# One graph layer (two SAGE layers, linear attention, feed-forward) on one core: output projection and feed-forward merged into one stage, biases and x added in layer two

## The chip, the cores and the metric

The kernel runs on 1 core of one Trainium2 chip. The metric is the device time in microseconds of one execution. TensorE is called PE, VectorE DVE, ScalarE ACT, GpSimd POOL and SyncE SP, as in the profile.

## The reference

1250 nodes with 1024 features, 20000 edges, all in float32. Two SAGE layers ("layer one", "layer two") and a linear attention read the normalised x; their sum goes through a feed-forward with quantised inputs, weights and hidden values:

```python
xn = layernorm(x)
x  = x + gnn(xn) + (attention(xn) @ w_out + b_out)
# gnn, layer two:  h @ W_self1 + mean(h over edges) @ W_neigh1 + b1
x  = x + ffn(layernorm(x))
# ffn:  h = act_quant(x) @ weight_quant(w1).T        1024 -> 512
#       h = silu(depthwise_conv1d(h) + conv_b)        over 3 neighbouring nodes
#       out = act_quant(h) @ weight_quant(w2).T       512 -> 1024
# act_quant: one scale a row, 127 / max|x|, rounded and clipped to [-128, 127]
```

## The kernel before

Nodes are cut into NT = 10 tiles of M = 125 rows, features into KC = 8 chunks of 128 (P). A float32 matrix product is made exact by `exact_product` (L127 to L135): each operand is split into a high and a low part, and each chunk takes three matmuls (hi x hi L132, hi x lo L133, lo x hi L134). Splitting a weight panel of 256 columns is a copy on ACT (hi) and a subtraction on DVE (lo).

The stages run one after the other, with a barrier and cleared semaphores between them: `stage_nodes`, `stage_sage0` (layer one), `stage_attention` (writes its output turned, as oT_hi and oT_lo, to DRAM), `stage_sage1` (layer two), `stage_mix` (output projection), `stage_ffn` (feed-forward). Within a stage each engine has its own instruction list and waits on semaphores; there is no planner, the order on each engine is as written.

`stage_sage1` runs over 4 panels of 256 output columns (`step(j)`). For each it makes the dense product with W_neigh for all tiles (ps_p), then for each tile the dense product with W_self (ps_s) and the aggregation with the adjacency (ps_a, L1665 and L1667). ACT scales the aggregate by one over the degree (`mean`, L1604), DVE adds it to ps_s (`mid`, L1632), SP stores mid to DRAM (L1579). mean and mid are double buffered; PE waits for the mid of two tiles back.

`stage_mix` loads the four panels of w_out at its start (L1725), splits them (ACT L1780, DVE L1805), and then for each tile loads o (the turned attention output, L1728 and L1729), mid and x, adds x and the biases to mid on POOL (L1772, L1774), and makes 48 products of 512 columns. DVE adds the projection to the base (L1822), takes statistics (L1825), and runs a chain of small and wide instructions (L1829 to L1849) for the layer norm, the largest value and the int8-like codes. ACT gives the square root (L1784). PE turns the codes (L1867), ACT copies them to qT (L1788). SP stores x1 to DRAM.

`stage_ffn` reloads x1, spreads the steps of the rows over partitions (PE L1955, ACT L2017), and makes the first dense product for all nodes (PE L1966) with the scaling (DVE L2078), the convolution (ACT L2025, DVE L2085 and L2087) and silu (ACT L2013). Then for each tile: turn (PE L1976), scale (DVE L2100 to L2105), steps (ACT L2033), codes (DVE L2111, L2112), turn (PE L1983), copy (ACT L2045), second dense (PE L1992), result: first half on DVE (L2118), second half on ACT (L2039) and POOL (L2058), and the store by SP (`spread_dma`, L108 and L109).

## Time and profile before

| | us |
|---|---|
| runs shown, median (lowest to highest) | 1591.71 (1588.37 to 1594.96) |
| profiled execution | 1585.47 |
| its span, first to last instruction | 1583.6 |
| mean granted PE clock | 0.963 |
| PE busy | 1435.7 |
| DVE busy | 737.3 |
| ACT busy | 554.4 |
| POOL busy | 357.0 |

Times in the profile count from the first instruction. A PE row's duration is that of one matmul through the array; matmuls overlap, so the pace is the distance between starts. PEld is the load of a matmul's stationary side. The granted clock is a share of 2.4 GHz, at 0.50 it is 1.2 GHz. In a timeline row the bracket is the engine's idle time before the instruction and what ended it. DMA-issuing instructions appear as SPq.

### The profile page before, as it was taken

What the parts mean: (1) busy time and instruction counts of PE and PEld (TensorE: products, weight loads), DVE (VectorE), ACT (ScalarE), POOL (GpSimd) and SP (SyncE); (2) the same over time, 40 slices, a digit from 0 to 9 for tenths busy, and PEclk for the clock granted to TensorE, in tenths of its full rate; (3) what the DMA queues carried; (4) which work ended last, traced back from release to release, by engine and by line L of the source; (5) the groups of instructions that cost most, each with busy time, mean ns of one, the idle gap of its engine ahead of it and who ended that gap; (6) DMA issues with size and microseconds to landing.
All of it is one profiled execution on the core that took longest, in us unless ns stands there. A gap on an engine that the chain in (4) does not pass through costs nothing. (4 is left out here: it accounts for less than half of the span.)

```text
span 1583.6 us, 25363 instructions
## 1 busy us (share of the span) xinstructions
PE 1435.7 (91%) x9720; PEld 1350.3 (85%) x9720; DVE 737.3 (47%) x1437; ACT 554.4 (35%) x1241; POOL 357.0 (23%) x381
## 2 busy tenths in 40 slices
PE   5899899999999799999999999499999999589676
PEld 4688899999998699999999998499999999467543
DVE  7667333131412355765765665320202010289866
ACT  2358512121311255665665666220202010200143
POOL 0001000000000348458557545200000000243203
PEclk9899999999999799999999999699999999799879
DMA  8231342232322602202202204680101000988454
GB/s 225 35 90 30 129 139 93 76 102 76 110 69 82 162 8 76 63 27 76 63 27 77 63 20 185 197 175 29 57 25 60 23 8 24 284 225 214 114 131 130
DMA packets 142255, 150.51 MB, mean 95 GB/s; under 512 B 42645, under 2 KB 125605, under 8 KB 141779
## 3 DMA queue, kind: packets, MB, share of 16 engines
q1 hardware_dynamic: 140400, 144.11, 32.0%
q0 software_dynamic: 1760, 5.12, 1.2%
q8 instruction: 61, 1.00, 0.3%
q14 instruction: 34, 0.28, 0.1%
HBM read 99.89 MB, written 49.31 MB: 94 GB/s over the span
## 5 line engine op out<-in xcount | busy, mean ns | idle before, releaser
L1213 ACT ACTIVATE att_feat<-att_ps_z,att_neg_max 125x256 f32<-125x256 f32 x320 | 133.6, 479 | 148.3 <-DVE att_neg_max L1317 68.7
L1317 DVE TENSOR_REDUCE att_neg_max<-att_ps_z 125x2 f32<-125x512 f32 x160 | 103.4, 683 | 55.3 <-PE att_ps_z L1425 54.5
L1166 POOL TENSOR_TENSOR att_k_lo<-att_feat,att_k_hi 125x512 fp32r<-125x512 f32 x80 | 108.5, 1357 | 6.4
L132 PE MATMUL sage_ps_p<-sage_wn_hi,turned_hi 128*125 128x256 f32 x320 | 90.9, 284 | 18.9 <-DVE sage_wn_lo L1616 18.9
L1632 DVE TENSOR_TENSOR sage_mid<-sage_ps_s,sage_mean 125x256 f32<-125x256 f32 x40 | 17.0, 425 | 176.4 <-ACT sage_mean L1604 174.9
L1665 PE MATMUL sage_ps_a<-sage_p_hi,sage_adj 125*125 125x256 f32 x400 | 96.4, 281 | 0.0
L1667 PE MATMUL sage_ps_a<-sage_p_lo,sage_adj 125*125 125x256 f32 x400 | 96.3, 281 | 0.0
L132 PE MATMUL sage_ps_p<-graph_wide_hi,turned_hi 128*125 128x256 f32 x320 | 90.8, 284 | 4.3 <-PEq L92 2.8
L133 PE MATMUL sage_ps_p<-sage_wn_lo,turned_hi 128*125 128x256 f32 x320 | 90.7, 284 | 0.0
L1156 POOL CAST att_v_hi<-att_raw_v 125x1280 fp32r<-125x1280 f32 x8 | 10.1, 1257 | 357.7 <-DMA att_raw_v<-v 351.8
L134 PE MATMUL sage_ps_p<-sage_wn_hi,turned_lo 128*125 128x256 f32 x320 | 90.5, 283 | 0.0
L133 PE MATMUL sage_ps_p<-graph_wide_lo,turned_hi 128*125 128x256 f32 x320 | 90.5, 283 | 0.0
L134 PE MATMUL sage_ps_p<-graph_wide_hi,turned_lo 128*125 128x256 f32 x320 | 90.4, 282 | 0.0
L132 PE MATMUL sage_ps_s<-sage_ws_hi,turned_hi 128*125 128x256 f32 x320 | 90.0, 281 | 0.0
L134 PE MATMUL sage_ps_s<-sage_ws_hi,turned_lo 128*125 128x256 f32 x320 | 89.9, 281 | 0.0
L133 PE MATMUL sage_ps_s<-sage_ws_lo,turned_hi 128*125 128x256 f32 x320 | 89.8, 281 | 0.0
L132 PE MATMUL mix_ps_x<-mix_w_hi,mix_o_hi 128*125 128x512 f32 x160 | 65.8, 412 | 24.2 <-DVE mix_w_lo L1805 18.9
L1410 PE MATMUL att_ps_g<-turned_hi,att_wk_hi 128*128 128x418 f32 (+1 forms) x192 | 71.9, 375 | 14.2 <-DVE att_wk_lo L1306 14.2
L990 PE MATMUL sage_ps_n<-graph_adj,sage_p_lo 125*128 125x418 f32 (+1 forms) x240 | 84.5, 352 | 0.0
L988 PE MATMUL sage_ps_n<-graph_adj,sage_p_hi 125*128 125x418 f32 (+1 forms) x240 | 84.4, 352 | 0.0
L1767 POOL TENSOR_TENSOR mix_bias<-mix_bias 128x1024 f32<-128x1024 f32 x1 | 2.4, 2382 | 360.7 <-DMA mix_bias<-in_L_mix_b_out 360.7
L1604 ACT ACTIVATE sage_mean<-sage_ps_a,all_inv_col 125x256 f32<-125x256 f32 x40 | 19.0, 475 | 179.8 <-PE sage_ps_a L1667 179.8
(273 smaller groups left out, 4561.8 us busy)
## 6 DMA issues: line engine op xcount, KB each, us to landing
sage_raw_f<-in_L_ffn_w SPq DMA_DIRECT2D x16, 512.0 KB, 4.0
adj_dram<-graph_adj SPq DMA_DIRECT2D x1, 5468.8 KB
sage_adj<-adj_dram SPq DMA_DIRECT2D x5, 1093.8 KB
att_raw_v<-v SPq DMA_DIRECT2D x8, 625.0 KB
oT_hi<-att_att_hi SPq DMA_DIRECT2D x40, 125.0 KB, 1.8
oT_lo<-att_att_lo SPq DMA_DIRECT2D x40, 125.0 KB, 2.0
turned_hi<-hT_hi SPq DMA_DIRECT2D x8, 625.0 KB
turned_lo<-hT_lo SPq DMA_DIRECT2D x8, 625.0 KB
```

What stands on the lines that cost most here:

```text
L132: pe.matmul(out, lh, rh, start=first, stop=False)
L133: pe.matmul(out, lh, rl, start=False, stop=False)
L134: last = pe.matmul(out, ll, rh, start=False, stop=final)
L988: pe.matmul(ps_n[t][:, 0:WIDTH[t]], p_hi[0:M, a, at], adj[0:M, a, cols(t)], start=(a == 0), stop=False)
L990: last = pe.matmul(ps_n[t][:, 0:WIDTH[t]], p_lo[0:M, a, at], adj[0:M, a, cols(t)], start=False, stop=(a == NT - 1))
L1166: nc.gpsimd.tensor_tensor(k_lo[0:M, t % 2, :], feat[0:M, t % 2, :], k_hi[0:M, t % 2, :].bitcast(F32), ALU.subtract).then_inc(k_ready, 1)
L1213: last = nc.scalar.activation(feat[0:M, t % 2, h * NF:(h + 1) * NF], ps_z[t % 2][0:M, h * NF:(h + 1) * NF], ACT.Exp, bias=neg_max[0:M, t % ...
L1317: nc.vector.tensor_reduce(neg_max[0:M, t % 2, :], ps_z[t % 2][0:M, :].rearrange("p (h f) -> p h f", h=2), AX_X, ALU.max, negate=True).then ...
L1410: pe.matmul(out, w_hi[n][:, k, :], xT_hi[:, k, cols(t)], start=(k == 0), stop=False)
L1604: nc.scalar.activation(mean[0:M, t % 2, :], ps_a[t % 2][0:M, 0:PW], ACT.Copy, scale=inv_col[0:M, t:t + 1]).then_inc(mean_ready, 1)
L1665: pe.matmul(ps_a[t % 2][0:M, 0:PW], adj[0:M, a, tile(t)], p_hi[0:M, a, :], start=(a == 0), stop=False)
L1667: last = pe.matmul(ps_a[t % 2][0:M, 0:PW], adj[0:M, a, tile(t)], p_lo[0:M, a, :], start=False, stop=(a == NT - 1))
```

## The change

`stage_mix` and `stage_ffn` become one `stage_tail`, with the order of each engine written out tile by tile. x1 stays in SBUF for all tiles, so it is neither stored to DRAM nor reloaded. The feed-forward works on pairs of tiles (250 columns) behind the projection: for an odd tile t the first dense product of the pair g = (t-3)/2 stands between the two halves of the tile's projection, and turns and second dense products of earlier tiles stand after them. Its buffers shrink to a pair's width; silu is written back into h; the codes of both quantisations are turned in one PSUM bank pair (ps_t), and some of the last tiles' turned activations go to the projection's banks ps_x0 and ps_x1 (`S_BANK`). The rounding step of the first quantisation moves from DVE to ACT (`quant`). ACT loads its tables with `fetch` ahead of use, alternating between square root and silu. The projection's matmuls read two panels of 256 columns each instead of 512 neighbouring ones. POOL loads the fourth panel of w_out and the feed-forward's weights, makes the sum of the second half of the result for tiles 0 to 7, and stores tiles 0 to 4; SP stores the others. For the last two tiles DVE makes both halves.

`stage_sage1` takes over the sum of the biases (POOL), loads x panel by panel, and adds it and the bias to mean before mid is made (two more DVE instructions a tile and panel). In its last panel it loads three of the four w_out panels, splits the first two, and loads the o tiles 0 and 1; for these it reuses adjacency and weight space as it becomes free, so the adjacency is laid out by pairs of tiles.

```diff
--- before
+++ after
-def stage_sage1(nc, space, w_neigh, w_self, hT_hi, hT_lo, adj_dram, inv_col, mid_dram, raw_n):
+def stage_sage1(nc, space, w_neigh, w_self, b_graph, b_out, x, w_out, hT_hi, hT_lo, adj_dram, inv_col, mid_dram, raw, w_hi, w_lo, adj,
+                oT_hi_dram, oT_lo_dram, out_hi, out_lo, out_raw, o_first):
...
-        adj = space.sb("adj", [P, NT, N], F32R)
-        raw = {"n": raw_n, "s": space.sb("raw_s", [P, KC, PW], F32)}
-        w_hi = {n: space.sb(f"w{n}_hi", [P, KC, PW], F32R) for n in "ns"}
-        w_lo = {n: space.sb(f"w{n}_lo", [P, KC, PW], F32R) for n in "ns"}
...
+            for v, to in ((b_graph, bias), (b_out, bias2)):
+                sp.dma_start(to[:, :], v.rearrange("(a n) -> a n", a=1).to_broadcast([P, D])).then_inc(bias_in, 16)
+            for t in range(2):
+                load_base(t, 0)
             for i in range(PAIRS):
                 at = slice(2 * i * M, 2 * (i + 1) * M)
-                spread_dma(sp, adj[:, :, at].bitcast(F32), adj_dram[:, :, at], adj_in[i])
+                spread_dma(sp, adj[:, i, :, :].bitcast(F32), adj_dram[:, :, at], adj_in[i])
...
+                else:
+                    sp.wait_ge(w_ready["n"], NPAN)
+                    sp.dma_start(out_raw[0][:, :, :], panel(w_out, 0, PW)).then_inc(out_in[0], 16)
                 for t in range(NT):
+                    if last and t == 3:
+                        sp.wait_ge(out_hi_ready, 1)
+                        sp.wait_ge(out_ready, 1)
+                        load_o(1)
+                    if last and t == 4:
+                        sp.wait_ge(agg_done, j * NT + 4)
+                        sp.dma_start(out_raw[1][:, :, :], panel(w_out, 1, PW)).then_inc(out_in[1], 16)
+                    if last and t == 6:
+                        sp.wait_ge(agg_done, j * NT + 6)
+                        sp.dma_start(out_raw[2][:, :, :], panel(w_out, 2, PW)).then_inc(out_in[2], 16)
+                    if last and t == 8:
+                        sp.wait_ge(agg_done, j * NT + 8)
+                        load_o(0)
                     sp.wait_ge(mid_ready, j * NT + (t + 3))
                     sp.dma_start(mid_dram[tile(t), ds(j * PW, PW)], mid[0:M, t % 2, :]).then_inc(mid_out[t % 2], 16)
+                    if t + 2 < NT:
+                        load_base(t + 2, j)
+                    elif not last:
+                        load_base(t + 2 - NT, j + 1)
...
+            sp.wait_ge(o_in, 64)
+            sp.wait_ge(out_in[2], 16)
+
+        @block.gpsimd
+        def _(pool):
+            pool.wait_ge(bias_in, 32)
+            nc.gpsimd.tensor_tensor(bias[:, :], bias[:, :], bias2[:, :], ALU.add).then_inc(bias_ready, 1)
...
+                    if last and t in SPLIT_AFTER:
+                        i = SPLIT_AFTER.index(t)
+                        act.wait_ge(out_in[i], 16)
+                        if i == 0:
+                            act.wait_ge(p_done, NPAN * NT)
+                        nc.scalar.copy(out_hi[:, i, :, :], out_raw[i][:, :, :]).then_inc(out_hi_ready, 1)
...
+                    dve.wait_ge(base_in[t % 2], j * (16 * NT // 2) + 16 * (t // 2 + 1))
+                    nc.vector.tensor_tensor(x_in[0:M, t % 2, :], x_in[0:M, t % 2, :], bias[0:M, ds(j * PW, PW)],
+                                            ALU.add).then_inc(base_ready, 1)
+                    dve.wait_ge(base_ready, j * NT + (t + 1))
+                    dve.wait_ge(mean_ready, j * NT + (t + 1))
+                    nc.vector.tensor_tensor(mean[0:M, t % 2, :], mean[0:M, t % 2, :], x_in[0:M, t % 2, :],
+                                            ALU.add).then_inc(sum_ready, 1)
+                    dve.wait_ge(sum_ready, j * NT + (t + 1))
...
-def stage_mix(nc, space, w_out, b_graph, b_out, x, oT_hi_dram, oT_lo_dram, mid_dram, ident_b, x1_dram, qT, unit_x,
...
-def stage_ffn(nc, space, conv_w, conv_b, x1_dram, out, ident, ident_b, w1T, w2T, unit_w, qT, unit_x):
...
+def stage_tail(nc, codes, between, rest, w_out, mid_dram, oT_hi_dram, oT_lo_dram, conv_w, conv_b, w1T_dram, w2T_dram, out,
...
+            for t in range(3):
+                load_mid(t)
+            for t in range(2, NT):
+                sp.wait_ge(x_done, place[t - 2, 1] + 1)
+                load_o(t)
+                if t + 1 < NT:
+                    load_mid(t + 1)
+            for u in range(OWN, NT):
+                sp.wait_ge(res_ready, u + 1)
+                if u < ALONE:
+                    sp.wait_ge(added, u + 1)
+                spread_dma(sp, out[tile(u), :], x1[:, u, :], res_out[1])
+            sp.wait_ge(res_out[0], 32 * OWN)
+            sp.wait_ge(res_out[1], 32 * (NT - OWN))
...
+            pool.dma_start(raw3[:, :, :], panel(w_out, 3, PW)).then_inc(raw_in, 16)
+            pool.dma_start(w1T[:, :, :], w1T_dram).then_inc(f_in, 16)
+            pool.dma_start(w2T[:, :, :], w2T_dram).then_inc(f_in, 16)
...
+            for u in range(ALONE):
+                pool.wait_ge(part_ready, u + 1)
+                nc.gpsimd.tensor_tensor(x1[0:M, u, BANK:D], res[0:M, u % 2, :], x1[0:M, u, BANK:D],
+                                        ALU.add).then_inc(added, 1)
+                if u < OWN:
+                    pool.wait_ge(added, u + 1)
+                    pool.wait_ge(res_ready, u + 1)
+                    spread_dma(pool, out[tile(u), :], x1[:, u, :], res_out[0])
...
+            def product(t, i):
+                n = place[t, i]
+                if i == 0 and t >= 2:
+                    pe.wait_ge(o_in[t % 2], 32 * (t // 2))
+                if i == 1 and t == 0:
+                    pe.wait_ge(w_ready, 2)
+                if n >= 2:
+                    pe.wait_ge(x_added, n - 1)
+                at = slice(2 * i, 2 * i + 2)
+                exact_product(pe, ps_x[n % 2][0:M, :].rearrange("p (a n) -> p a n", n=PW),
+                              [(o[t % 2][:, 0, k, :], o[t % 2][:, 1, k, :], w_hi[:, at, k, :], w_lo[:, at, k, :])
+                               for k in range(KC)]).then_inc(x_done, 1)
+
...
+            def first_dense(g):
+                a, b = GROUPS_T[g]
+                if g == 0:
+                    pe.wait_ge(f_in, 32)
+                pe.wait_ge(kept, b)
+                for c in range(HC):
+                    if c == 1:
+                        pe.wait_ge(row_ready, g + 1)
+                    if HC * g + c >= 2:
+                        pe.wait_ge(h_ready, HC * g + c - 1)
                     for k in range(KC):
+                        last = pe.matmul(ps_h[c % 2][:, 0:(b - a) * M], w1T[:, k, c * P:(c + 1) * P],
+                                         qT[:, k, g % 2, 0:(b - a) * M], start=(k == 0), stop=(k == KC - 1))
                     last.then_inc(h_done, 1)
...
+            def turn_s(u):
+                pe.wait_ge(s_ready, HC * (whose(u) + 1))
+                if u in (5, 6):
+                    pe.wait_ge(x_added, len(UNITS))
+                elif u:
+                    pe.wait_ge(y2_ready, S_FREE[u] if u in S_FREE else u)
                 for c in range(HC):
+                    last = pe.transpose(bank_s(u)[0:M, c * P:(c + 1) * P], h[:, c, tile(u)], ident[:, :])
                 last.then_inc(s_turned, 1)
...
+            product(0, 0)
+            product(1, 0)
+            product(0, 1)
+            product(1, 1)
+            product(2, 0)
+            turn(0, 0)
+            product(2, 1)
+            turn(1, 0)
+            for t in range(3, NT):
+                product(t, 0)
+                if t % 2:
+                    g = (t - 3) // 2
+                    spread_steps(g)
+                    first_dense(g)
+                    product(t, 1)
+                    if g >= 1:
+                        turn_code(2 * g - 2, t - 2)
+                    if g >= 2:
+                        second_dense(2 * g - 3)
+                    turn(t - 1, max(2 * g - 1, 0))
+                else:
+                    g = (t - 4) // 2
+                    if g >= 1:
+                        turn_s(2 * g - 1)
+                        second_dense(2 * g - 2)
+                    product(t, 1)
+                    if g >= 1:
+                        turn_code(2 * g - 1, t - 2)
+                    turn_s(2 * g)
+                    turn(t - 1, 2 * g)
+            turn_s(5)
+            second_dense(4)
+            turn_s(6)
+            turn(LAST_T, 5)
+            spread_steps(NG - 1)
+            turn_code(5, LAST_T)
+            first_dense(NG - 1)
+            second_dense(5)
+            turn_s(7)
+            turn_code(6, LAST_T)
+            turn_s(8)
+            second_dense(6)
+            turn_s(9)
+            for u in (7, 8, 9):
+                turn_code(u, LAST_T)
+                second_dense(u)
...
+            def quant(t):
+                act.wait_ge(var_ready, t + 1)
+                nc.scalar.activation(norm_x[0:M, t, 3:4], norm_x[0:M, t, 2:3], ACT.Sqrt).then_inc(root_ready, 1)
+                act.wait_ge(scaled, t + 1)
+                nc.scalar.activation(y[0:M, :], y[0:M, :], ACT.Copy, bias=ROUND,
+                                     scale=norm_x[0:M, t, 7:8]).then_inc(q_ready, 1)
...
+            for t in range(3, NT):
+                if t % 2:
+                    g = (t - 3) // 2
+                    row(g)
+                    convolve(g)
+                    fetch(ACT.Sqrt)
+                    if g >= 1:
+                        keep_code(2 * g - 2)
+                    keep(t - 1)
+                    quant(t)
+                    if g >= 2:
+                        second_half(2 * g - 3)
+                    if t == LAST_T:
+                        fetch(ACT.Silu)
+                else:
+                    g = (t - 4) // 2
+                    if g >= 1:
+                        steps(2 * g - 1)
+                        second_half(2 * g - 2)
+                        keep_code(2 * g - 1)
+                    keep(t - 1)
+                    quant(t)
+                    steps(2 * g)
+                    fetch(ACT.Silu)
...
+            def hidden(g):
+                scale_h(g, 0)
+                scale_h(g, 1)
+                for c in range(HC):
+                    convolve(g, c)
+                    if c + 2 < HC:
+                        scale_h(g, c + 2)
...
+            for t in range(3, NT):
+                if t % 2:
+                    g = (t - 3) // 2
+                    if g >= 1:
+                        codes2(2 * g - 2)
+                    add(t, 0)
+                    hidden(g)
+                    if g >= 2:
+                        first_half(2 * g - 4)
+                    add(t, 1)
+                    norm(t)
+                    if t == LAST_T:
+                        scale(5)
+                    codes_of(t)
+                    if g >= 2:
+                        first_half(2 * g - 3)
+                else:
+                    g = (t - 4) // 2
+                    add(t, 0)
+                    if g >= 1:
+                        scale(2 * g - 1)
+                        codes2(2 * g - 1)
+                    add(t, 1)
+                    norm(t)
+                    scale(2 * g)
+                    codes_of(t)
+            codes2(5)
+            scale(6)
+            first_half(4)
+            hidden(NG - 1)
+            codes2(6)
+            first_half(5)
+            scale(7)
+            scale(8)
+            codes2(7)
+            first_half(6)
+            scale(9)
+            codes2(8)
+            first_half(7)
+            codes2(9)
+            both_halves(8)
+            both_halves(9)
```

## Rows read from the trace of the kernel before

**Rows 1.** Busy time by stretch, from the windows view; PEclk is the granted clock.

```profile
core 0: us, PE busy (x) PEld busy (x) DVE busy (x) ACT busy (x) POOL busy (x), PEclk, DMA share, GB/s
1044.00:1346.00 302.00, 301.63 (x2550) 301.42 (x2549) 45.79 (x80) 42.18 (x80) 0.00 (x0) 1.00 0.15 42
1363.00:1492.00 129.00, 120.20 (x544) 94.24 (x544) 102.82 (x183) 14.95 (x20) 50.73 (x21) 0.96 0.82 223
1492.00:1536.00 44.00, 25.21 (x137) 16.07 (x138) 28.52 (x52) 17.32 (x23) 0.00 (x0) 0.75 0.56 129
1536.00:1584.00 48.00, 30.57 (x157) 18.62 (x156) 32.79 (x80) 18.23 (x31) 12.70 (x10) 0.89 0.35 108
```

**Rows 2.** PE timeline in the projection: start, duration, engine, line.

```profile
1439.69 0.39 PE L132 MATMUL mix_ps_x<-mix_w_hi,mix_o_hi 128*125 128x512 f32 x1
...
1442.49 0.61 PE L1867 MATMUL mix_ps_t<-all_ident_b,mix_code 125*128 125x125 bf16 x8
1442.91 0.48 PE L132 MATMUL mix_ps_x<-mix_w_hi,mix_o_hi 128*125 128x512 f32 x1
```

**Rows 3.** DVE timeline, tile 9 of the projection.

```profile
1493.25 0.67 DVE L1822 TENSOR_TENSOR mix_x<-mix_ps_x,mix_mid 125x512 f32<-125x512 f32 x1
...
1499.29 0.74 DVE L1846 TENSOR_SCALAR mix_y<-mix_y,mix_big 125x1024 f32<-125x1024 f32 x1
...
1500.80 0.69 DVE L1849 TENSOR_SCALAR mix_code<-mix_y 125x1024 bf16<-125x1024 f32 x1
```

**Rows 4.** One DVE instruction and the POOL addition beside it.

```profile
1448.61 2.06 DVE L1837 TENSOR_TENSOR mix_rs<-mix_rs 125x1 f32<-125x1 f32 x1
...
1448.26 2.40 POOL L1774 TENSOR_TENSOR mix_mid<-mix_mid,mix_bias 125x1024 f32<-125x1024 f32 x1
```

**Rows 5.** PE's waits and cold products in the projection; SP's issue of an o tile.

```profile
1362.87 0.76 PE L132 MATMUL mix_ps_x<-mix_w_hi,mix_o_hi 128*125 128x512 f32 x1 [17.24 <-DVE mix_w_lo L1805]
...
1372.41 0.50 PE L132 MATMUL mix_ps_x<-mix_w_hi,mix_o_hi 128*125 128x512 f32 x1 [1.63 <-DVE mix_w_lo L1805]
...
1394.62 0.79 PE L132 MATMUL mix_ps_x<-mix_w_hi,mix_o_hi 128*125 128x512 f32 x1 [5.23 <-DMA mix_o_lo<-oT_lo]
1395.20 0.63 PE L133 MATMUL mix_ps_x<-mix_w_lo,mix_o_hi 128*125 128x512 f32 x1
1395.63 0.63 PE L134 MATMUL mix_ps_x<-mix_w_hi,mix_o_lo 128*125 128x512 f32 x1
...
1386.74 0.94 SPq L1728 DMA_DIRECT2D mix_o_hi<-oT_hi  x1
```

**Rows 6.** Groups of instructions from 1345 on: count, busy us, mean ns, idle before.

```profile
L1805 DVE TENSOR_TENSOR mix_w_lo<-mix_raw,mix_w_hi 128x2048 fp32r<-128x2048 f32 x4 | 9.2, 2292 | 16.5 <-ACT mix_w_hi L1780 16.5
...
L1788 ACT COPY codes_qT<-mix_ps_t 128x1000 bf16 x8 | 8.0, 1001 | 58.1 <-PE mix_ps_t L1867 58.1
...
L1780 ACT CAST mix_w_hi<-mix_raw 128x2048 fp32r<-128x2048 f32 x4 | 7.6, 1904 | 16.3 <-DMA mix_raw<-in_L_mix_w_out 16.3
...
L2085 DVE SCALAR_TENSOR_TENSOR ffn_mixed<-ffn_h,ffn_cw,ffn_mixed 128x625 f32<-128x625 f32 x8 | 6.9, 863 | 0.0
```

**Rows 7.** PE timeline in the feed-forward, at full clock.

```profile
1523.21 4.40 PE L1966 MATMUL ffn_ps_h<-codes_qT,codes_w1T 128*128 128x418 bf16 x24 [0.33 <-DVE ffn_h L2078]
...
1559.46 0.66 PE L1976 MATMUL ffn_ps_s<-all_ident,ffn_s 128*125 128x128 f32 x4
1560.29 1.94 PE L1992 MATMUL ffn_ps_h<-codes_w2T,ffn_codeT 128*125 128x512 bf16 x8 [0.17 <-ACT ffn_codeT L2045]
```

**Rows 8.** Layer two's last DVE addition, SP's next DMA, the kernel's last addition.

```profile
1346.23 0.42 DVE L1632 TENSOR_TENSOR sage_mid<-sage_ps_s,sage_mean 125x256 f32<-125x256 f32 x1 [4.78 <-ACT sage_mean L1604]
...
1350.26 1.05 SPq L1725 DMA_DIRECT2D mix_raw<-in_L_mix_w_out  x2
...
1578.08 1.26 POOL L2058 TENSOR_TENSOR ffn_res<-ffn_res,ffn_x 125x512 f32<-125x512 f32 x1 [0.92 <-ACT ffn_res L2039]
```

**Rows 9.** ACT timeline: a table load.

```profile
1520.24 1.28 ACT L2013 ACT_TABLE_LOAD   x1
```

More of the change, by code:

```diff
@@ new lines, in convolve, with steps @@
+            def convolve(g):
+                middle(g, 0)
+                middle(g, 1)
+                for c in range(HC):
+                    silu(g, c)
+                    if c + 2 < HC:
+                        middle(g, c + 2)
+            def steps(u):
+                act.wait_ge(scale_ready, u + 1)
+                if u >= 2:
+                    act.wait_ge(code2_ready, u - 1)
+                nc.scalar.activation(y2[0:M, u % 2, :], bank_s(u)[0:M, :], ACT.Copy, bias=ROUND,
+                                     scale=unit[0:M, u, 2:3]).then_inc(y2_ready, 1)
@@ L2179, in program @@
[L2179 removed]
+    late = Space(nc, "late", later.at)
+    w1_hi, w1_lo = {"n": late.sb("wn_hi", [P, KC, PW], F32R)}, {}
+    adj1 = late.sb("adj", [P, PAIRS, NT, 2 * M], F32R)
+    w1_lo["n"] = late.sb("wn_lo", [P, KC, PW], F32R)
+    w1_raw = {"n": next_raw, "s": late.sb("raw_s", [P, KC, PW], F32)}
+    w1_hi["s"], w1_lo["s"] = late.sb("ws_hi", [P, KC, PW], F32R), late.sb("ws_lo", [P, KC, PW], F32R)
@@ new lines, in program @@
+    o_kept = [o_wide[:, 1 - b, 0:2 * KC * M].rearrange("p (i k n) -> p i k n", i=2, k=KC) for b in range(2)]
+    stage_sage1(nc, Space(nc, "sage1", late.at), W_neigh1, W_self1, b1, b_out, x, w_out, xT_hi, xT_lo, adj_dram, inv_col, mid,
+                w1_raw, w1_hi, w1_lo, adj1, oT_hi, oT_lo, out_hi, out_lo, (next_raw, out_raw1, out_raw2), o_kept)
+    codes, between, rest = (Space(nc, f"tail{i}", at) for i, at in enumerate((small.at, late.place["wn_hi"] + 4 * D * KC + 8 * KC * M, late.at)))
@@ L2182 @@
+    stage_tail(nc, codes, between, rest, w_out, mid, oT_hi, oT_lo, ffn_conv_w, ffn_conv_b, w1T_dram, w2T_dram, out,
+               ident, ident_b, unit_w, out_hi, out_lo, out_raw2, o_kept)
 INPUTS = ["x", "L0_gnn_W_self0", "L0_gnn_W_neigh0", "L0_gnn_b0", "L0_gnn_W_self1", "L0_gnn_W_neigh1",
```

668 lines of the change are left out of this document (298 added, 370 removed).

## The prediction

> **What bounds the kernel now.** I first cut the span by stage (the windows view). Layer two runs to 1346 with PE busy for 301.6 of 302 us at full clock [rows 1]. So layer two has no room on PE, and much on DVE, ACT and the DMA engines (share 0.15). Then come 17.24 us with no PE work at all [rows 5], 129 us of output projection, 44 and 48 us of mostly feed-forward with PE busy for 25 and 31 of them [rows 1]. The change is about these last 238 us.
>
> Next, the PE timeline inside the projection [rows 2]: twelve products are issued between 1439.69 and 1442.49, which is 0.233 us each, and the eight transposes of a tile take the 0.42 to 1442.91. One tile (48 products) is 11.2 + 0.4 = 11.6 us. The projection is therefore bound by PE there, and its floor is 480 x 0.233 = 111.7 us. At the granted half clock a product takes 0.43 (1395.20 to 1395.63 [rows 5]). On DVE a tile takes 8.24 us from the second half's addition at 1493.25 to the end of its codes at 1501.49 [rows 3], and about 9.6 with the first half's sum and statistics (two more of 0.67). With POOL at work beside it single DVE instructions stretch: one on a single column per partition takes 2.06 us and ends when POOL's addition ends [rows 4]. In the feed-forward neither engine is full: DVE, ACT and PE wait for one another in turn.
>
> **The part before the merged stage.** Layer two gets 80 DVE additions (base and sum, at most the 0.42 of the present one), 40 loads of x, two bias loads, one POOL addition, and in its last pass the split of two of the four w_out panels (ACT 1.90, DVE 2.29 [rows 6]), three w_out panels and four o loads. DVE sat idle for 4.78 us before each of its additions there [rows 8], and a tile lasts 5.2, so the additions and each split fit under a tile; some 11 MB more of DMA over 330 us fit a share of 0.15. SP now waits for the split and for finished aggregations ahead of the last `mid` stores; those stores are double buffered and a tile apart, so I cost that at nothing. If that cover fails, one late `mid` holds the next PE tile: bound 0 to 5 us. The one visible addition is the last tile's sum, 0.4 us. The old stage went from the last addition (1346.65) to its first DMA at 1350.26 in 3.6 us [rows 8]; the new stage's first product waits for nothing else, as its weights and tiles are there. So it starts at S = 1350.7 instead of 1362.9 [rows 5]: 12.2 us gained. The barrier's idle lowers the clock as now: about eleven products at 0.43 cost 2.1.
>
> **The merged stage, on PE.** Beside the products each pair of tiles brings: two spreads of steps (0.3), 32 matmuls of 250 columns for the first dense (24 of 418 take 4.2 [rows 7], so 0.105 each, 3.4), per tile four turns of `h` (0.83, from 1559.46 to 1560.29 [rows 7]), four of codes (0.23, half of the eight's 0.42 and a little), and eight for the second dense, 1.75 at full clock (1.94 with the last one's tail [rows 7]).
>
> The order is written out, so I follow it. A unit (t,i) is the 24 products of tile t and column half i, 24 x 0.233 = 5.6 us. Until unit (3,1) is done: eight units = 44.7, cold clock 2.1, turns 0.8, spread and first dense 3.7. Tile 2's o can only load once (0,1) is done, 5.6 us ahead of its use; before, PE got its tile 7.9 us after the load was issued [rows 5]: 2.3 us of waiting. w_out's last two panels are split meanwhile: table load 1.3, then ACT, DVE, ACT, DVE 1.9 + 2.3 + 1.9 + 2.3 = 9.7 plus hand-overs, below the 13.3 that PE needs for its first two units; this hides unless POOL's load of the fourth panel takes over 7 us. DVE reaches (3,0) late: its chain of three tiles makes PE wait 2.2 for `h`. Sum 55.8.
>
> Each later pair, counted from one odd tile's second unit to the next: PE work is four units 22.4, dense and spreads 3.7, turns 1.6, which is 27.7 for the pair 3 to 5; one more turn of `h` (0.8), the codes (0.46) and one second dense (1.75) make 30.7 for 5 to 7; another second dense 32.5 for 7 to 9. DVE waits come on top. For the pair 7 to 9, with 0 at the end of (7,1): PE codes, second dense of tile 1, turn of 6 to 2.4, unit (8,0) to 8.0, turns of `h` to 8.8. Then it needs the result of tile 1 from DVE. That stands behind the norm and codes of tile 7: 8.2 [rows 3], plus 1.4 because ACT does the copy of the turned tile 6 (1.0 [rows 6]) ahead of the root, plus 0.9 for the POOL addition that runs beside the codes [rows 4], plus 0.75 for the result itself (a sum of 512 columns out of PSUM takes 0.67 [rows 3], and a hand-over): 11.3. PE waits 2.5. Second dense and (8,1) to 18.7, small turns and (9,0) to 25.7, first two chunks of the dense to 27.7. DVE has tile 8 to 28.5 and then 0.9 codes, 1.4 for (9,0), 0.4 for `h` (one pass over 250 columns, an estimate from the 0.47 of the convolution below): 31.2. PE waits 3.5, then 1.7 and 5.6: 38.5. By the same count the pairs 3 to 5 and 5 to 7 take 30.7 and 34.3. The last unit (9,1) ends at S + 55.8 + 30.7 + 34.3 + 38.6 = S + 159.4.
>
> Moving the rounding step to ACT saves DVE 0.74 and makes it wait some 1.2 (1024 elements against the 1000 of the copy, 1.0 [rows 6]); dropping two small links saves 0.4: together nothing, and 8.2 holds. The old POOL additions of 2.4 us each, two a tile, are gone; the bound on what POOL's new ones still block is 0 to 1.3 a tile (one takes 1.26 [rows 8]); I take 0.9 a pair on the path, as the other falls where DVE has slack.
>
> **The end.** From S + 159.4: norm and codes of tile 9 with the root behind the copy 9.9, result of tile 3, codes of 5, scale of 6 and result of 4 to 15.4, first `h` at 16.5; convolution of four chunks (250 columns, about 0.47 each where 625 take 0.87 [rows 6], with ACT between) to 22.2; silu, turns, then scale, codes, dense and result of tiles 6 to 9 interleaved, to 36.9. PE pauses over 5 us there and comes back at half clock; I add 3: 40. The present kernel goes from its last addition's end (1579.34) to 1583.6: 4.3 [rows 8]. What goes with the old seam (the round trip of x1 through DRAM on SP's queue, a barrier, the wide first dense alone) is in this count, as nothing of the old timeline is kept. The final tiles' stores stand on SP, those of tiles 0 to 4 on POOL behind the addition of their tile; the next addition is two tiles' results away, so I cost both queues at nothing. Bounds of this part: 30, if nothing waits, to 55, if each of the last six tiles costs a tenth of the present closing 48 us [rows 1] behind 26 for the parts up to silu.
>
> Sum: 1350.7 + 159.4 + 40 + 4.3 = **1554.4** against the span of 1583.6, 29.2 less. The profiled execution took 1585.5; the median of the three runs shown is 1591.7, so I forecast 1562.5 for the median.
>
> ACT gets some ten table loads where there were two, each 1.28 in the trace [rows 9]. They stand after work that waits anyway, so the sum has them at zero. The Trainium skill, "ScalarE: Activation LUTs", section "What ACT_TABLE_LOAD costs", gives a switch about 2.66 us with the drain behind it; by that the sum would be some 2 us longer (an estimate), as the load before `h` would end just after `h` comes. The row shows only the 1.28 [rows 9].
>
> **Rivals.** (A) the forecast, 0.55. (B) PE bounds the merged stage: DVE's chain proves short enough, and the waits of 2.2 + 3.0 + 3.6 + 6.1 = 14.9 vanish: 1548. For it: DVE at 9.6 a tile beside 16 of PE. Against: it gets about six more of feed-forward, and both queues are in order. 0.17. (C) The clock: before 1394.62 PE waited 5.23 us [rows 5], and products behind it went at half clock. If each of the eight pauses on the path, two a pair, sends the clock down and costs 2.1, the median is 1579. Against: my pauses are 2 to 3.6 us; the one of 1.63 before 1372.41 began with a product of 0.50, where cold ones began with 0.76 and 0.79 [rows 5]. 0.15.
> By the Trainium skill, "TensorE: Matmul & The Clock Gate", section "HAM oscillation — how this bites in real kernels", bursts broken by waits start cold again and again, so that rule stands with C; the trace agrees for the wait of 5.23 us.
> (D) The change doesn't overlap what it says: the written order lets the feed-forward of six tiles slide behind the last product, the end takes 65 instead of 40: 1588, no difference. 0.07. (E) Slower: the merged stage mixes many short matmuls and waits, and the clock stays at 1.2 GHz for long stretches. Each product at half clock costs 0.194 more; from 37 us over my forecast, 190 of the 480 cold, the kernel is slower by over 0.5% (1600 and more). For it: the 44 us from 1492 on have a granted clock of 0.75 [rows 1]. Against: the last 48 us, as broken up, had 0.89 and the projection 0.96. 0.06.
>
> **Numbers.** Within 0.5% (8 us) a measurement can't tell this kernel from no change. The range takes B's 1548 less the unknown bounds (1544) to C's 1579 and the longer end (1582), leaving out D, E and some of the tails, 0.2 in all. Faster 0.87, same 0.07, slower 0.06.
>
> **What would show it.** The first product about 5 us after the last aggregation, at half clock; a wait of 2 to 3 us for the o tile of tile 2; products at 0.233; about 38 us between the ends of (7,1) and (9,1), with PE waiting once for DVE's result and once for `h`; small POOL stretches on DVE; the last product near 1510, and 40 to 45 us behind it. Wrong if layer two's PE is no longer full, if the clock over the merged stage is under 0.9, or if the pair takes 33 (B) or over 43.

## The result and the profile after

The changed kernel takes 1575.89 us (median of 5 runs, 1572.94 to 1582.07), the kernel before 1589.62 beside it (1586.66 to 1594.96): ratio 0.9927, 95% interval 0.9909 to 0.9945. It is 13.7 us faster, where 29.2 were forecast: the direction and the range (1544 to 1582) held, the size did not. The profiled execution took 1578.88 us with a span of 1577.1; the forecast for that span was 1554.4. So 22.7 us are to be found.

The windows view of the changed kernel, with layer two's first stretch, layer two, and three stretches of the merged stage:

```profile
core 0: us, PE busy (x) PEld busy (x) DVE busy (x) ACT busy (x) POOL busy (x), PEclk, DMA share, GB/s
1022.00:1050.00 28.00, 26.75 (x204) 26.76 (x205) 6.71 (x10) 4.79 (x9) 2.39 (x1) 0.87 1.12 216
1044.00:1346.00 302.00, 291.88 (x2450) 291.67 (x2449) 76.19 (x153) 44.90 (x80) 0.00 (x0) 0.98 0.28 74
1400.00:1480.00 80.00, 72.31 (x395) 57.15 (x394) 55.93 (x132) 30.63 (x49) 1.49 (x1) 1.00 0.39 104
1480.00:1520.00 40.00, 34.67 (x184) 26.49 (x183) 26.90 (x63) 15.97 (x26) 4.73 (x6) 0.96 0.19 52
1520.00:1577.00 57.00, 35.77 (x213) 25.07 (x211) 38.63 (x87) 26.50 (x46) 9.67 (x11) 0.86 0.23 73
```

Layer two's window, 301.63 us of PE before [rows 1], has 291.88 now at a clock of 0.98. "Layer two's PE is no longer full" was one of the forecast's own signs of being wrong. From 1400 to 1480 the merged stage is what was forecast: PE at 72.31 of 80 us, at full clock through its short waits. The view of waits for PE, from layer two on (us in all, times, longest):

```profile
PE tail_ps_o L1966 <- DVE tail_x L2230: 11.6, 2, 8.6
PE sage_ps_s L132 <- DVE sage_mid L1700: 10.1, 1, 10.1
PE tail_ps_h L1934 <- ACT tail_step_row L2047: 6.1, 4, 2.0
PE tail_ps_x L132 <- PEq L92: 5.2, 1, 5.2
PE tail_ps_x L132 <- DVE tail_x L2162: 3.7, 2, 3.5
PE tail_ps_h L1934 <- DVE tail_h L2194: 2.9, 4, 0.8
```

Two large ones were not in the forecast: 10.1 us in layer two and 3.5 early in the merged stage. The timelines of SP, ACT, DVE and PE around the first one (an SP row's duration is the time that the issue took):

```profile
1019.99 1.95 SPq L1589 DMA_DIRECT2D sage_bias<-in_L_mix_b_out  x1
...
1022.74 0.65 SPq L108 DMA_DIRECT2D late_adj<-adj_dram  x1
...
1049.40 5.84 SPq L109 DMA_DIRECT2D late_adj<-adj_dram  x1
1055.63 0.72 SPq L1576 DMA_DIRECT2D later_next_raw<-in_L_gnn_W_neigh  x1
...
1069.48 1.90 ACT L1642 CAST late_wn_hi<-later_next_raw 128x2048 fp32r<-128x2048 f32 x1 [14.61 <-DMA later_next_raw<-in_L_gnn_W_neigh]
...
1071.41 2.29 DVE L1675 TENSOR_TENSOR late_wn_lo<-later_next_raw,late_wn_hi 128x2048 fp32r<-128x2048 f32 x1 [16.08 <-ACT late_wn_hi L1642]
...
1074.53 0.42 DVE L1700 TENSOR_TENSOR sage_mid<-sage_ps_s,sage_mean 125x256 f32<-125x256 f32 x1
...
1075.01 0.58 PE L132 MATMUL sage_ps_s<-late_ws_hi,turned_hi 128*125 128x256 f32 x1 [10.12 <-DVE sage_mid L1700]
```

Read it upwards. PE waits for the first tile's `mid`. In DVE's order that stands behind the split of the second W_neigh panel, and so does `mean` in ACT's; the panel's load is the last of the queue that begins with biases, x tiles and five pairs of `adj`. In the trace of the kernel before, the same split began in time:

```profile
1043.77 0.43 SPq L1564 DMA_DIRECT2D later_next_raw<-in_L_gnn_W_neigh  x1
...
1057.21 1.91 ACT L1591 CAST sage_wn_hi<-later_next_raw 128x2048 fp32r<-128x2048 f32 x1 [4.55 <-DMA later_next_raw<-in_L_gnn_W_neigh]
```

ACT already waited 4.55 us for that panel before the change; the split began 12 us later now. From layer two's first product to its last aggregation it is 323.7 us before (1021.67 to 1345.35) and 336.8 after (1023.25 to 1360.02).

The second wait: the load of w_out's fourth panel (POOL), its split (ACT), and PE's products, again from the timelines after the change:

```profile
1366.02 0.95 POOL L1872 DMA_DIRECT2D tail_raw<-in_L_mix_w_out  x1 [334.95 <-POOLq L92]
...
1377.33 1.90 ACT L2020 CAST late_out_hi<-tail_raw 128x2048 fp32r<-128x2048 f32 x1 [8.53 <-DMA tail_raw<-in_L_mix_w_out]
...
1382.59 0.46 PE L132 MATMUL tail_ps_x<-late_out_hi,late_o 128*125 128x512 f32 x1 [3.45 <-DVE tail_x L2162]
...
1384.49 0.63 PE L133 MATMUL tail_ps_x<-late_out_lo,late_o 128*125 128x512 f32 x1
```

It is 11.3 us from issue to split, against the 7 that would have been hidden. DVE's split stands before its first additions, so PE, which needs a PSUM bank back, waits for `tail_x`. Products from 1384.07 to 1387.05 were 0.43 apart, half clock; eight of them cost 1.6 us.

### The profile page after: what moved, and what is told of

The parts are those of the page before. It is cut to its first block and busy times, and to the rows that moved or that the text cites. A ratio compares the mean times of both kernels' runs of the same rounds, so it can differ in the third digit from the quotient of the medians.

```text
span 1577.1 us, 25304 instructions
## 1 busy us (share of the span) xinstructions
PE 1432.4 (91%) x9784; PEld 1352.9 (86%) x9784; DVE 741.5 (47%) x1511; ACT 582.7 (37%) x1293; POOL 315.0 (20%) x374
## 5 line engine op out<-in xcount | busy, mean ns | idle before, releaser
L132 PE MATMUL sage_ps_p<-late_wn_hi,turned_hi 128*125 128x256 f32 x320 | 91.2, 285 | 21.3 <-DVE late_wn_lo L1675 21.3
L132 PE MATMUL sage_ps_s<-late_ws_hi,turned_hi 128*125 128x256 f32 x320 | 91.2, 285 | 10.1 <-DVE sage_mid L1700 10.1
L1738 PE MATMUL sage_ps_a<-sage_p_hi,late_adj 125*125 125x256 f32 x400 | 96.4, 281 | 0.0
L1740 PE MATMUL sage_ps_a<-sage_p_lo,late_adj 125*125 125x256 f32 x400 | 96.3, 281 | 0.0
L133 PE MATMUL sage_ps_p<-late_wn_lo,turned_hi 128*125 128x256 f32 x320 | 91.2, 285 | 0.0
L133 PE MATMUL sage_ps_s<-late_ws_lo,turned_hi 128*125 128x256 f32 x320 | 90.8, 284 | 0.0
L134 PE MATMUL sage_ps_p<-late_wn_hi,turned_lo 128*125 128x256 f32 x320 | 90.8, 284 | 0.0
L134 PE MATMUL sage_ps_s<-late_ws_hi,turned_lo 128*125 128x256 f32 x320 | 90.7, 283 | 0.0
L133 PE MATMUL sage_ps_p<-graph_wide_lo,turned_hi 128*125 128x256 f32 x320 | 90.5, 283 | 0.0
L1156 POOL CAST att_v_hi<-att_raw_v 125x1280 fp32r<-125x1280 f32 x8 | 10.1, 1257 | 358.2 <-DMA att_raw_v<-v 352.3
L132 PEld LDWEIGHTS sage_ps_p<-late_wn_hi,turned_hi 128*125 128x125 f32 x320 | 60.7, 190 | 21.5 <-issue 21.5
L132 PE MATMUL tail_ps_x<-late_out_hi,late_o 128*125 128x512 f32 x160 | 66.2, 414 | 9.2 <-PEq L92 5.2
```

Source lines behind the costliest of these rows:

```text
L132: pe.matmul(out, lh, rh, start=first, stop=False)
L133: pe.matmul(out, lh, rl, start=False, stop=False)
L134: last = pe.matmul(out, ll, rh, start=False, stop=final)
L1738: pe.matmul(ps_a[t % 2][0:M, 0:PW], adj[0:M, t // 2, a, of(t)], p_hi[0:M, a, :], start=(a == 0), stop=False)
L1740: last = pe.matmul(ps_a[t % 2][0:M, 0:PW], adj[0:M, t // 2, a, of(t)], p_lo[0:M, a, :], start=False, stop=(a == NT - 1))
```

## The experiments

One table first, from the traces: layer two from its first product to its last aggregation, and, with 0 at the merged stage's first product, the start of DVE's addition for (3,1), (5,1), (7,1) and (9,1) and the start of the last DVE operation. All in us; ratios have 95% intervals and are to the kernel before, measured beside each run.

| kernel | ratio | layer two | (3,1) | (5,1) | (7,1) | (9,1) | last |
|---|---|---|---|---|---|---|---|
| changed | 0.9927 (0.9909, 0.9945) | 336.8 | 62.8 | 92.9 | 126.9 | 166.4 | 205.9 |
| changed again | 0.9945 (0.9925, 0.9965) | 335.2 | 64.4 | 96.1 | 130.1 | 169.8 | 209.4 |
| weights_ahead | 0.9895 (0.9864, 0.9926) | 324.7 | 62.6 | 92.8 | 126.8 | 166.4 | 206.1 |
| layout_alone (of before) | 1.0009 (0.9989, 1.0028) | 324.1 | | | | | |
| bias_behind | 0.9953 (0.9935, 0.9970) | 331.5 | 65.8 | 95.9 | 129.9 | 169.6 | 209.2 |
| raw3_sync | 0.9907 (0.9879, 0.9934) | 334.9 | 56.9 | 87.1 | 121.0 | 160.6 | 200.0 |
| row_first | 0.9964 (0.9938, 0.9990) | 334.4 | 67.0 | 98.7 | 132.6 | 172.2 | 211.9 |
| two_fixes | 0.9876 (0.9851, 0.9900) | 328.0 | 58.9 | 89.0 | 123.0 | 164.3 | 203.1 |
| h_first | 0.9895 (0.9869, 0.9921) | 333.5 | 63.0 | 92.1 | 124.7 | 162.9 | 201.6 |
| by_due_time | 0.9841 (0.9825, 0.9857) | 323.0 | 60.3 | 90.5 | 124.5 | 164.1 | 203.7 |
| all | 0.9820 (0.9788, 0.9853) | 323.1 | 58.1 | 87.2 | 119.8 | 158.0 | 197.2 |
| all_again | 0.9783 (0.9760, 0.9807) | 323.2 | 55.1 | 84.2 | 116.9 | 155.0 | 194.0 |

Stages ahead of the change spread by more than some of these effects: layer two's first product came between 1018.7 and 1028.8 in these traces. That is why the traces are compared stage by stage. The merged stage varies too: up to (3,1) it takes 62.6 to 67.0 us in the traces with the fourth panel on POOL, and 55.1 to 60.3 in those with it on SP. Some pairs come out 1.5 us longer in one trace of the same order than in another: in changed again the pair 3 to 5 takes 31.7, in changed 30.2. There the clock fell to half behind pauses of PE of 1.50 and 0.75 us; the same two pauses in the trace of changed left it at 1.00. The rows of changed again, the longer pause from the PE timeline and the stretch behind it from the windows view (a granted clock of 0.50):

```profile
1447.15 1.03 PE L1934 MATMUL tail_ps_h<-tail_qT,tail_w1T 128*128 128x250 bf16 x8 [1.50 <-ACT tail_step_row L2047]
...
1448.70:1452.10 3.40, 3.17 (x16) 2.31 (x17) 2.64 (x7) 2.09 (x4) 0.00 (x0) 0.50 0.01 2
```

**The second W_neigh panel ahead.** SP's new order:

```
 for i in range(PAIRS):
     spread_dma(sp, adj[:, i, :, :] ...)
+    if i == 0:
+        sp.wait_ge(w_ready["n"], 1)
+        load_w("n", 1)
```

> The changed kernel, but in layer two SyncE issues the load of the second panel of W_neigh right after the first pair of adj tiles instead of behind all five. Theory (the second panel's weights come late, ScalarE and VectorE stand in front of them in their order, and the first aggregation's results wait behind that): the wait of 10.1 us on TensorE near 1075 us goes or shrinks under 2, with it the cold products behind it (2.4), and the kernel is 10 to 12.5 us faster than the changed one (about 1564). Rival (VectorE's two new additions in front of each mid hold TensorE): the wait stays above 7 us and the time within 3 us of 1576. Rival (the adj tiles themselves come late, as the loads are slower): a wait on adj_in appears in the wait's place, gain under 5.

Measured: the split begins at 1056.29 without waiting for a DMA, the wait is 1.2 us, layer two 324.7. That is 12.1 less than the changed kernel's, although the DVE additions, biases and x loads are all there. The cause is shown: not the additions, the place in the queue. The whole kernel gained less than the expected 10 to 12.5 us: 1569.3 against 1575.9, and by the ratios 5 us against the first measurement of the changed kernel and 8 against the second, with intervals that overlap. So it is the trace that carries this finding; in its profile layer two began 2.3 us later, which takes back part of the 12.1.

**The adj layout alone, in the kernel before.**

> The kernel before with one part of the change alone: the adj tiles of layer two are stored pair by pair in SBUF (1000 bytes a piece, packed) instead of as columns of one wide tile. Theory (the layout lowers the rate at which adj lands): the five pairs take about 32 us instead of 26, the load of the second W_neigh panel is issued near 1050 instead of 1044, and TensorE gets a wait of 1 to 6 us in the first panel; time 0 to 6 us above the kernel before. Rival (the layout costs nothing, the rate is lowered by the bias and x loads beside it or by the place in SBUF): 26 us for adj, no wait, time the same within 3 us.

The rival was right: the panel's load is issued at 1043.01 (1043.77 before), PE doesn't wait, and the ratio is 1.0009.

**Biases and first x tiles behind adj.** The two loops of loads moved below that of `adj`.

> The changed kernel, but in layer two the two bias loads and the first two x loads are issued behind the adj tiles instead of ahead of them. Theory (the queue before the second panel's weights is what counts, these four loads are a small part of it): adj ends 2 to 6 us sooner, and since the weights still stand behind everything, TensorE's wait of 10.1 us shrinks by 0 to 5 us; time 1570 to 1577. Rival (the four small loads ahead are the whole cause, their broadcast slowing the rest): the adj tiles are back at 26 us, the wait is under 2 us, time near 1565.

adj's issues took 26.2 us again (1018.29 to 1044.50), against 32.5 in the changed kernel; but biases and x still stood ahead of the panel, issued at 1048.47, and the wait was 5.8. The time, 1577.3, is just above what the theory gave and no better than the changed kernel's: the 5 us that layer two gives don't show in the median, and this run's merged stage waited longer for the fourth panel (4.2 us against 3.5) and for tile 2's o (1.6 against 0.3). One thing more can be read here: the same loads, from the one behind W_self's panel to the issue of W_neigh's, took 30.2 us (1018.29 to 1048.47), and 36.3 in the changed kernel's order (1019.37 to 1055.63).

**Same bytes, read as plain rows.** `x[0:128, :]` and `x[128:256, :]` in place of the two biases. This kernel leaves the biases out of the result, and there is one execution of it, so no ratio.

> The changed kernel, but the two bias loads ahead of the adj tiles, each of one row of 1024 numbers to all 128 partitions, are loads of 128 rows of x of the same size (the biases are left out, rows of x are added in their place). Theory (what slows the adj tiles to 32 us from 26 is that 128 reads of one row go ahead of them): adj back to 26 or 27 us, TensorE's wait near 1075 shrinks from 10.1 to 4 to 6 us. Rival (it is their bytes, 1 MB at some 220 GB/s being 4.7 us, wherever they are read from): adj takes about 31 to 32 us and the wait stays at 9 to 10.

adj took 32.6 us from first issue to the panel's, the wait was 10.5: the rival. In this trace it doesn't matter that one row is read 128 times. In the changed kernel 1.3 MB stood ahead, 5.8 us at the 224 GB/s of the trace before; yet the rate in 1030 to 1055 was 183 to 196 GB/s in the changed kernel and the five runs that kept its order in layer two, and 224 in the kernel before and in layout_alone, at the same DMA share of 1.12 to 1.13; it was 217 in bias_behind and 222 in by_due_time. Bytes explain about half of the 12 us by which the panel was late (an estimate); the rest goes with the order, and why the rate fell stays open.

**The fourth panel by SP.**

```
-    pool.dma_start(raw3[:, :, :], panel(w_out, 3, PW)) ...     (first on POOL)
+    sp.dma_start(raw3[:, :, :], panel(w_out, 3, PW)) ...       (first on SP)
```

> The changed kernel, but the load of the fourth w_out panel at the start of the merged stage is issued by SyncE ahead of its mid loads instead of by GpSimd. Theory (issue by GpSimd took 11.3 us from issue to ScalarE's split, where 7 would have hidden it): the panel is there 3 to 5 us sooner, TensorE's wait of 3.45 us near 1382 goes and the half clock behind it (1.6): 3 to 5 us faster than the changed kernel, about 1572. Rival (the transfer itself is that slow, or VectorE's split and its first addition are late anyway): under 1 us.

From SP the panel took 5.9 us from its issue (1364.19) to the split; ACT's row:

```profile
1370.05 1.90 ACT L2020 CAST late_out_hi<-tail_raw 128x2048 fp32r<-128x2048 f32 x1 [2.57 <-DMA tail_raw<-in_L_mix_w_out]
```

PE's wait is gone, and the merged stage is 5.9 us shorter (the median is 4.2 lower, where 3 to 5 were expected). In the traces that left this load on POOL the wait was 3.5 to 6.1 us. Two things changed at once: the issuing engine, and the place, as the load now stands ahead of SP's three `mid` loads. Which of them did it was not separated.

**The changed kernel again, as control.**

> The changed kernel once more, as a control on the chip of the next three. Every theory: about 1576, 0.9927 of the kernel before; in layer two the wait of 10.1 us again and adj tiles that take about 32 us; in the merged stage the wait of 3.45 us for the fourth panel again.

Both waits came again, with other sizes: 9.1 in layer two, 5.4 for the panel, and adj's issues took 31.1 us. The ratio, 0.9945, has an interval that overlaps the first one's.

**The row of steps ahead of silu's table load.**

```
-fetch(ACT.Silu)          # end of the even tile
 row(g)
+fetch(ACT.Silu)
 convolve(g)
```

> The changed kernel, but ScalarE copies the row of steps ahead of loading silu's table, not behind it. Theory (VectorE is as late as ScalarE there: its addition of the projection's result and then h follow at the same time, so the table load costs nothing on the path): the waits for the row (6.1 us in four) go, the waits for h (2.9 in four) grow by about as much, and the time is within 1.5 us of the changed kernel. Rival (each table load of 1.28 us is on TensorE's path): waits for h stay at 2.9, 4 to 6 us faster.

The waits for the row went to 0.4 and those for `h` rose, from the view of waits:

```profile
PE tail_ps_h L1934 <- DVE tail_h L2193: 8.9, 4, 2.3
```

They are 9.3 together, and 9.0 in the changed kernel: moving the table load gains nothing, because DVE was as late. The pairs 5 to 7 and 7 to 9 take 33.9 and 39.6, as in the changed kernel; 3 to 5 takes 31.7, as in changed again, with half clock behind a pause of 2.26. The median, 1581.3, is 2.2 above that of changed again, within its spread (1571.9 to 1589.3).

**Both orders: row first, `h` first on DVE.** ACT's order is that of row_first; DVE's for an odd tile, in short:

```
-add(t, 0)
 scale_h(g, 0)
 scale_h(g, 1)
+add(t, 0)
```

> The changed kernel with ScalarE's copy of the row ahead of silu's table load (as in the run row_first, which gave nothing by itself) and, on VectorE, the first two scalings of h ahead of the addition of the projection's result instead of behind it. Theory (both engines stood in TensorE's way there, each behind the other, and VectorE waits 2.5 us for TensorE's next unit right after, so it has room): the waits for row and h together, 9.0 us, shrink to under 3, the merged stage is 4 to 6 us shorter, and the kernel that much faster than the changed one. Rival (the stage is bound by VectorE through the norm and codes that follow, and what TensorE gains in the pair it waits for there): under 2 us, with the waits for VectorE's result or codes grown by 3 or more.

The waits for row and `h` fall to 3.9 together. Pairs: 29.1, 32.6, 38.2, where they were 30.2, 33.9, 39.6. With both moved, some 1.3 us a pair come out, where ACT's order alone gave nothing. DVE's order alone was not run, so how much of this needs both isn't shown. DVE had room: in the changed kernel it sat 2.5 us waiting for PE's next unit right behind. The stage is 4.3 us shorter than the changed kernel's (201.6 against 205.9), at the low end of the 4 to 6 expected, and the waits stayed above the expected 3.

**The two fixes.**

> The changed kernel with the second panel of W_neigh loaded right behind the first pair of adj tiles, the biases and the first x tiles behind the third pair, and the fourth w_out panel loaded by SyncE ahead of mid. Theory (the two misses of the forecast are two separate queue orders and add up): layer two back to 324 to 325 us from its first product to its last aggregation, no wait over 2 us in it, the merged stage 5 to 6 us shorter, 16 to 20 us faster than the changed kernel, about 1558. Rival (what one gives, the other takes back, or the adj tiles come late for the later pairs): under 12 us, a wait on adj or on the biases.

A miss in size. Layer two took 328.0, with a wait of 2.9: DVE stood 10.41 us for the x tile of tile 2, whose load SP could issue only behind the whole queue.

```profile
1074.00 0.43 DVE L1696 TENSOR_TENSOR sage_x_in<-sage_x_in,sage_bias 125x256 f32<-125x256 f32 x1 [10.41 <-DMA sage_x_in<-in_x]
```

The time, 1565.1, is 14.0 us below changed again, which was measured beside it, and 10.8 below the first measurement, not 16 to 20.

**By due time.** First adj pair, W_neigh panel, biases and x, other pairs, and W_self's second panel only at the fourth `mid`.

> The changed kernel with layer two's first loads in the order in which they are due: first pair of adj tiles, second panel of W_neigh, biases and first x tiles, other adj tiles, and the second panel of W_self only at the fourth mid; the fourth w_out panel loaded by SyncE ahead of mid. Theory (in the run two_fixes the wait of 2.9 that was left came from the x tile of tile 2, whose load stood behind the whole queue; the queue has 39 us of work and 55 us to do it in, so an order exists in which nothing waits): no wait over 0.5 us in layer two, 323.7 to 325 us from its first product to its last aggregation, 2 to 4 us less than in two_fixes; about 1562. Rival (the biases ahead of adj lower the rate for all that follows, as in the changed kernel, and some x tile is late again): a wait of 1 to 4 us near 1068 to 1080, time as two_fixes.

PE is full, with 78 us of DVE beside it, and the median is 1560.3 where about 1562 was expected:

```profile
1050.00:1344.00 294.00, 294.00 (x2490) 294.00 (x2488) 77.97 (x157) 44.51 (x78) 0.00 (x0) 1.00 0.27 76
```

Layer two takes 323.0 us and its merged stage begins at 1349.98; the forecast was 1350.7.

**All of it.**

> The run by_due_time with the order of the run h_first as well. Theory (independent parts, the gains add up): 4 to 6 us faster than by_due_time, near 1557. Rival (the merged stage's gain doesn't show there either): within 2 us of by_due_time.

Measured: 1558.4 (1553.4 to 1562.7), 1.9 us under by_due_time, which by the expectation's words is the rival. The trace said otherwise, with a merged stage of 197.2 against 203.7; the next run measures the same kernel once more.

> The run all once more, in five rounds, since its time and that of by_due_time had intervals that overlap (0.9788 to 0.9853 and 0.9825 to 0.9857) while its trace has a merged stage 6.5 us shorter. Theory (the gain is there and the spread comes from the stages before layer two, which began at 1024.5 in that profile and at 1017.2 in the other's): 0.979 to 0.982 of the kernel before, about 4 to 6 us under by_due_time's 0.9841. Rival (the gain doesn't reach the median): 0.983 to 0.985.

Now the theory: 1549.76 us against 1585.98, ratio 0.9783, and a merged stage of 194.0. It is the fastest version here, 2.2% below the kernel before. The order alone isn't worth all of the 6.5 to 9.7 us between the merged stages: the three pairs give 3.9 of it, the stretch up to (3,1) 2.2 to 5.2. In that stretch by_due_time has half clock behind a pause of 1.93 us and both by_due_time and all wait 1.6 to 1.7 for tile 2's o, where all_again waits 0.2.

## Why the prediction was off

**What failed, first:** "some 11 MB more of DMA over 330 us fit a share of 0.15". On this ground the new loads at the head of layer two were put at nothing in the sum, and only SP's waits ahead of the last `mid` stores were weighed (these did cost nothing). The 0.15 is a mean over a window that begins at 1044 [rows 1], where the queue's busy stretch was almost over. The window just ahead of it shows the queue in the kernel before:

```profile
1022.00:1050.00 28.00, 28.00 (x223) 28.00 (x223) 5.75 (x10) 5.17 (x10) 0.00 (x0) 0.93 1.13 224
```

A share of 1.13 is all sixteen DMA engines full. The new loads stand at the head of this queue, and everything behind moves by their time and by the lower rate. That costs the wait of 10.1 and 2.4 of cold products behind it (23 matmuls in 1075 to 1080, where the kernel before has 45). The clock of 0.87 in layer two's first stretch, where it was 0.93 before, goes with another 0.6: its first 240 products take 31.2 us instead of 30.6. Together that is the 13.1 by which layer two is longer. With the 1.6 by which it began later in this profile and 0.1 at the seam, S is 14.8 late. The last tile's sum of 0.4 lies behind the last aggregation and was in the forecast. The bound of "0 to 5 us" for a late `mid` was drawn from one tile's slack, not from the queue ahead of it. weights_ahead and by_due_time took the wait back.

**Second:** "this hides unless POOL's load of the fourth panel takes over 7 us". The condition was right, and its outcome was put at nothing without a row that showed it: the load took 11.3. The wait of 3.45 and the half clock behind it are 5 us; raw3_sync took 5.9 off. The Trainium skill, "DMA: Bandwidth & Descriptors", section "Anatomy of one DMA — SWDGE (gpsimd) path", gives a fit of 2.0 us plus the bytes at 436 GB/s, an estimate of 4.4 us for this 1 MB. The trace doesn't agree, with 11.3 us here. The panel was not alone: w1T, w2T and three `mid` tiles were issued within 1.5 us of it. In raw3_sync the same loads were issued within 3 us behind it, and it took 5.9.

**What held.** With the panel loaded by SP, (9,1) comes at 160.6 where the end of its products was forecast at 159.4, and the pairs took 30.2, 33.9 and 39.6 against 30.7, 34.3 and 38.6. Products were 0.233 apart, and the first one came 5.2 us after the last aggregation, at half clock. PE's wait for tile 1's result, forecast at 2.5, is the first row here:

```profile
1503.90 3.39 PE L1966 MATMUL tail_ps_o<-tail_w2T,tail_codeT 128*125 128x512 bf16 x8 [2.98 <-DVE tail_x L2230]
...
1543.46 3.64 PE L1966 MATMUL tail_ps_o<-tail_w2T,tail_codeT 128*125 128x512 bf16 x8 [8.62 <-DVE tail_x L2230]
```

Eight such matmuls take 1.94 at full clock [rows 7]; 3.39 says that they went at half clock behind the pause, which costs 1.5. The pair was still only 1.0 over its forecast, as the wait for `h` was shorter. The second row is in the end, which took 40.3 us from (9,1) to the last DVE operation's end, and 4.9 more, against 40 and 4.3.

**What was right only in sum.** In the pairs the wait for `h`, 3.5 in the forecast of 7 to 9, is 2.1 (1.3 for the row of steps and 0.75 for `h`), and the cold second dense of 1.5 was not in it. Up to (3,1) the wait for tile 2's o, forecast at 2.3, is 0.3 (0 to 1.7 over the traces). In its place PE waited 1.8 for tile 1's codes, most of it in the row below, and before (3,1) 2.6 instead of 2.2:

```profile
1409.34 0.61 PE L1910 MATMUL tail_ps_t<-all_ident_b,tail_code 125*128 125x125 bf16 x8 [1.62 <-DVE tail_code L2187]
```

So part of the good agreement is luck: misses of opposite sign that nearly cancel.

The sum, then: 14.8 (S) + 7.0 + 0.3 (the end) + 0.6 (behind it) = 22.7. The 7.0 lie all ahead of (3,1), which came at 62.8 where its end was forecast at 55.8: 5 are the panel. Of the other 2, the waits just named give only 0.2 (1.8 for tile 1's codes and 0.4 before (3,1), less 2.0 at tile 2's o); 1.8 stay open.

**The rivals.** B (PE alone bounds): refuted, the waits stand in the view of waits. C (each pause lowers the clock) gives nearly the measured time, 1579, but not by what happened: of its eight pauses on the path, one did it in this trace. From 1400 to 1480 PE paused eight times for 0.20 to 1.95 us at a granted clock of 1.00. The pause of 2.98 was followed by half clock, as were those of 3.45, 8.62 and 10.12. Between these the length of the pause doesn't settle it. A pause of 1.89 in the end of this trace was followed by half clock as well:

```profile
1556.95 0.70 PE L1945 MATMUL tail_ps_s<-all_ident,tail_h 128*125 128x128 f32 x4 [1.89 <-ACT tail_h L2062]
...
1558.54 3.39 PE L1966 MATMUL tail_ps_o<-tail_w2T,tail_codeT 128*125 128x512 bf16 x8
```

So was one of 1.50 in changed again and one of 1.93 in by_due_time, and in row_first one of 2.26 while two of 2.25 were not. From layer two on, in the twelve traces of the changed kernel and its variants, every pause of 2.9 us and more was; the pause of 1.89 in the end was in eleven of twelve, that of 1.33 in the pair 5 to 7 in none of eight. So C's mechanism is there, worth 1.5 us in the pairs and 1.6 behind the panel in this trace, and at further places in some of the others. The Trainium skill, "TensorE: Matmul & The Clock Gate", section "HAM oscillation — how this bites in real kernels", has the rule that stood with C, that bursts broken by waits start cold again and again. The traces agree for the waits of 2.9 us and more, and for those of 1.3 to 2.3 us at some places and not at others. D: the end took 40, not 65. E: no long cold stretch, the granted clock from 1400 to the end is 1.00, 0.96 and 0.86 in the three windows.

## What to carry over

A DMA share is to be read in the stretch where the new loads are issued, not over the stage: the queue was full from about 1020 to 1055, and a mean taken from 1044 on gave 0.15. Order a stage's first loads by when each is due, and look at who stands behind the waiting split in each engine's order. Where PE waits for two engines in turn, moving one can show nothing, as ACT's table load did here; look at what the other engine does at the same moment before calling the first one free.

## What the runs showed of the hardware

With the DMA engines at a share of 1.13, some issues on SP's queue take long: the 127 KB remainder of an adj pair 4 to 6.5 us, and 10.06 once (two_fixes), where the first one of the kernel before took 1.80. While such a row lasts SP issues nothing else, so everything in its order moves with it. Not every issue is slow there: W_neigh's panel right behind the last remainder took 0.43 in the kernel before.

A table load took 1.28 us, and the next operation began right behind it (1447.43 to 1448.72 in the changed kernel). The rows show no drain ahead of it either: the operation before it ended at 1447.41.

And 1 MB issued by POOL reached its reader after 11.3 us, and after 5.9 when SP issued it, ahead of its own loads.
